# Cross-attention and routed FFN on one core: another order of the side work in a pipelined attention step

**Profiler page.** One profiled execution on the slowest core, in us unless ns is written; L12 is line 12 of the kernel. 1 busy time (PEld: TensorE's weight loads), 2 busy tenths in 40 slices (PEclk: granted clock), 3 DMA queues, 4 the chain that ended last, 5 costly groups with the idle time before them and its releaser, 6 DMA issues.

```text
span 2283.2 us, 76352 instructions
## 1 busy us (share of the span) xinstructions
PE 2031.5 (89%) x20269; PEld 1409.3 (62%) x20270; DVE 1570.6 (69%) x4770; ACT 1487.6 (65%) x3558; POOL 1385.6 (61%) x2121
## 2 busy tenths in 40 slices
PE   3889999999999998999999999999982999989997
PEld 3555556666656665656556655666551777768886
DVE  3577777877787778777777777777752666644443
ACT  2567777777777777777777777777760444435553
POOL 5346666666666666666666766666552455546655
PEclk8799999999999999999999999999995999999999
DMA  4676666666666666666666666666625899867784
GB/s 127 183 205 188 171 178 175 181 170 179 179 175 170 182 179 174 173 172 189 174 170 170 190 166 175 171 183 179 169 71 186 282 298 294 290 202 239 235 245 139
DMA packets 583280, 432.50 MB, mean 189 GB/s; under 512 B 434070, under 2 KB 507930, under 8 KB 582688
## 3 DMA queue, kind: packets, MB, share of 16 engines
q1 hardware_dynamic: 547872, 342.28, 54.7%
q0 software_dynamic: 30720, 84.99, 10.0%
q10 hardware_dynamic: 4608, 4.26, 0.6%
HBM read 235.18 MB, written 200.47 MB: 191 GB/s over the span
## 4 chain that ended last, share of the span: by engine, by line
PE 33%; SPq 30%; DMA 14%; issue 10%; DVE 5%; POOL 4%; ACT 2%; ACTq 1%; DVEq 0%; POOLq 0%
SPq L360 15%; PE mx_ps L714 11%; SPq L367 9%; DMA x_in<-in_x 7%; PE ms_ps L727 5%; DMA stack_dram<-kp 4%; SPq L375 4%; PE st_ps L706 3%; PE mx_ps L469 3%; PE o_ps L502 2%; PE ms_ps L551 2%; DMA stacks<-stack_dram 2%; PE o_ps L722 1%; PE ms_ps L530 1%; DVE mx L914 1%
## 5 line engine op out<-in xcount | busy, mean ns | idle before, releaser
L775 ACT ACTIVATE prob<-st_ps 128x512 f32<-128x512 f32 x1024 | 607.4, 601 | 383.9 <-PE st_ps L462 371.3
L914 DVE TENSOR_REDUCE mx<-mx_ps 128x4 f32<-128x512 f32 x1024 | 697.1, 686 | 183.7 <-PE mx_ps L469 182.8
L469 PE MATMUL mx_ps<-stacks 48*128 48x128 bf16 x4096 | 409.5, 222 | 85.8 <-DVE mx L914 44.7
L462 PE MATMUL st_ps<-stacks 50*128 50x128 bf16 x4096 | 407.3, 221 | 0.3 <-ACT prob L775 0.3
L469 PEld LDWEIGHTS mx_ps<-stacks 48*128 48x128 bf16 x4096 | 232.7, 95 | 255.7 <-DVE mx L914 95.9
L502 PE MATMUL o_ps<-prob,v_sb 128*32 128x256 f32 x4096 | 332.4, 397 | 0.9 <-ACT oT L766 0.9
L714 PE MATMUL mx_ps<-w_gu_sb,prob 128*128 x1152 | 301.6, 385 | 0.0
L1311 POOL DMA_INDIRECT rows_dram<-stacks x144 | 141.6, 983 | 150.0 <-DVE stacks L1113 139.0
L1119 DVE TENSOR_TENSOR prob<-prob,mx_ps 128x128 f32<-128x128 f32 x288 | 82.8, 288 | 217.6 <-ACT prob L856 212.9
L462 PEld LDWEIGHTS st_ps<-stacks 50*128 50x128 bf16 x4096 | 230.1, 95 | 3.8 <-issue 1.9
L851 ACT ACTIVATE prob<-st_ps 128x256 f32<-128x256 f32 x288 | 110.7, 384 | 154.6 <-PE st_ps L706 149.3
(11 more groups left out here) (199 smaller groups left out, 4708.1 us busy)
## 6 DMA issues: line engine op xcount, KB each, us to landing
stacks<-stack_dram SPq DMA_DIRECT2D x512, 192.0 KB
stacks<-rows_dram SPq DMA_DIRECT2D x144, 260.0 KB
stack_dram<-kp SPq DMA_DIRECT2D x128, 256.0 KB, 5.5
stack_dram<-qp SPq DMA_DIRECT2D x64, 384.0 KB, 5.4
stacks<-rows_dram SPq DMA_DIRECT2D x144, 132.0 KB
stacks<-base_dram SPq DMA_DIRECT2D x144, 128.0 KB
x_in<-in_x SPq DMA_DIRECT2D x64, 256.0 KB
c_in<-in_ctxT SPq DMA_DIRECT2D x64, 256.0 KB
```

Source lines behind the costliest of these rows:

```text
L462: return pe.matmul(st_ps[k % 2][:, i * P:(i + 1) * P], k_st[p][64 * h:64 * h + KROWS, u, j, :], q_st[p][64 * h:64 * h + KROWS, u, j, :], s ...
L469: return pe.matmul(mx_ps[k % 2][:, i * P:(i + 1) * P], q_st[p][64 * h:64 * h + ROWS, u, j, :], k_st[p][64 * h:64 * h + ROWS, u, j, :], sta ...
L775: nc.scalar.activation(prob[k % 4][:, :], st_ps[k % 2][:, :], ACT.Exp, scale=float(HALF) ** -0.5).then_inc(a_exp, 1)
L914: v.tensor_reduce(mx[:, u, c * CHUNK:(c + 1) * CHUNK], mx_ps[k % 2][:, :].rearrange("p (c n) -> p c n", c=CHUNK), AX.X, ALU.max).then_inc( ...
```

**Old kernel.**

- time, median of 3 (lowest to highest): 2286.72 us (2274.63 to 2287.14)
- the profiled execution's own time; its span: 2284.96 us; 2283.2 us
- busy over the span: PE, DVE, ACT, POOL: 89%, 69%, 65%, 61%
- busy in 800 to 1060 us: PE, DVE, ACT, POOL: 239.30, 203.55, 196.81, 173.88 us of 260
- granted TensorE clock in 800 to 1060 us: 1.00
- share of the DMA engines in 800 to 1060 us: 0.64
- two successive copies of h2T on ScalarE (one a step) start: 924.44 and 949.64 us
- in the chain of waits: one attend (L502 x8); one turn of outputs (L513 x4): 0.57 us; 0.44 us

**Reference program.**

```python
x = x + xattn(ctx_1024, layernorm(x))      # 128 sequences, 128 x 256; 16 heads of 16, each two score maps of 8
x = x + moe(layernorm(x))                  # 16 experts, top 2, and one shared expert

# xattn:  q = dec @ Wq.T; k = enc @ Wk.T; v = enc @ Wv.T
att = softmax(einsum("bhtd,bhnd->bhtn", q, k) * scale)        # 2 * 16 maps
att = att[:, :, 0] - lam * att[:, :, 1]
out = einsum("bhtn,bhnd->bhtd", att, v)

# moe:
shared = (silu(x @ ws_gate) * (x @ ws_up)) @ ws_down
scores = sigmoid(x @ gate_w.T)
topk_w, topk_idx = top_k(scores, 2); topk_w = 2.5 * topk_w / topk_w.sum()
routed = sum over the two experts of topk_w * (silu(x @ w_gate) * (x @ w_up)) @ w_down
return routed + shared
```

**Modification.** On bank M0 the order of users becomes values (slots 1, 2), logits (slot 4), shared down product (slots 8, 9), keys (slots 11, 14); it was logits (0), values (2, 4), shared down (7, 8), keys (11, 13). The transposes of the normed rows for the router go from slot 14 to 13, and ScalarE copies them in slot 14, the keys in slot 15. The ScalarE and VectorE work that follows from the logits moves with them: exponential at slot 5, `best_two` at 6, `choice` at 7 behind `shared_hidden`, `places` at 10, `positions` at 11. The first turn of outputs and its `combine` go one slot ahead, the statistics of the two inputs of a norm one slot back, and GpSimd's third scatter goes behind the residual.

```diff
@@ -35,8 +35,8 @@
 TOPK = 2
 
 
-COMBINE_AT = (9, 13)
-TURN_AT = (8, 12, 15)
+COMBINE_AT = (8, 13)
+TURN_AT = (7, 12, 15)
 
 
 class Step:
@@ -563,9 +563,9 @@
             def clear(it, bank, n):
 
                 a, b, d, r = it.plus(3), it.plus(1), it.plus(-1), it.plus(-2)
-                users = {"M0": (((a_e, 1, r, 1),), ((a_v, 1, b, 1),), ((a_dn, 1, r, 1),), ((a_k, 2, a, 2),)),
+                users = {"M0": (((a_v, 1, b, 1),), ((a_e, 1, r, 1),), ((a_dn, 1, r, 1),), ((a_k, 2, a, 2),)),
                          "M1": (((v_x, 1, a, 1),), ((v_sh, 1, r, 1),), ((v_q, 1, a, 1),), ((a_h, 1, d, 1),)),
-                         "TO": (((a_mT, 2, it, 2),), ((v_cb, 4, d, 4),), ((v_pf, 1, r, 1),), ((v_cb, 4, it, 1),),
+                         "TO": (((a_mT, 2, it, 2),), ((v_cb, 4, d, 4),), ((v_cb, 4, it, 1),), ((v_pf, 1, r, 1),),
                                 ((a_mT, 2, b, 1),), ((v_cb, 4, it, 2),), ((v_cb, 4, it, 3),))}[bank]
                 for i, user in enumerate(users):
                     if it.k is None or i == (n - 1) % len(users):
@@ -579,46 +579,40 @@
                     clear(it, "M1", 0)
                     wait(pe, a_n1, 2, a, 2)
                     turn(xn, M1, p_xT)
-                if k == 0 and do_r:
-                    clear(it, "M0", 0)
-                    wait(pe, a_h, 1, r, 1)
-                    logits().then_inc(p_lg, 1)
                 if k == 1 and do_c:
                     clear(it, "TO", 0)
                     turn_max(it, 1)
-                if k in (2, 4) and do_b:
+                if k in (1, 2) and do_b:
+                    if k == 1:
+                        clear(it, "M0", 0)
+                    mm = value(b, k - 1)
                     if k == 2:
-                        clear(it, "M0", 1)
-                    mm = value(b, k // 2 - 1)
-                    if k == 4:
                         mm.then_inc(p_v, 1)
                 if k in (3, 5) and do_r:
                     if k == 3:
                         clear(it, "M1", 1)
+                        wait(pe, a_h, 1, r, 1)
                     mm = gate_up(k // 2 - 1)
                     if k == 5:
                         mm.then_inc(p_su, 1)
                 if k == 3 and do_d:
                     clear(it, "TO", 1)
                     turn_out(d, 3)
-                if k == 6 and do_r:
-                    clear(it, "TO", 2)
-                    wait(pe, v_hot, 1, r, 1)
-                    flat = hot[:, :, :, :].rearrange("p u k e -> p (u k e)")
-                    pe.matmul(TO[:, 0:2 * E2], upper[:, :], flat, start=True, stop=True)
-                    pe.matmul(TO[:, 2 * E2:4 * E2], onesb[:, :], flat, start=True, stop=True).then_inc(p_pf, 1)
-                if k in (7, 8) and do_r:
-                    if k == 7:
+                if k == 4 and do_r:
+                    clear(it, "M0", 1)
+                    logits().then_inc(p_lg, 1)
+                if k in TURN_AT and do_c:
+                    h = TURN_AT.index(k)
+                    clear(it, "TO", (2, 5, 6)[h])
+                    turn_out(it, h)
+                if k in (8, 9) and do_r:
+                    if k == 8:
                         clear(it, "M0", 2)
                         wait(pe, v_sh, 1, r, 1)
-                    u = k - 7
+                    u = k - 8
                     mm = pe.matmul(M0[:, u * D:(u + 1) * D], sh_h[:, u * P:(u + 1) * P], ws_dn_sb[:, :], start=True, stop=True)
-                    if k == 8:
+                    if k == 9:
                         mm.then_inc(p_sd, 1)
-                if k in TURN_AT and do_c:
-                    h = TURN_AT.index(k)
-                    clear(it, "TO", (3, 5, 6)[h])
-                    turn_out(it, h)
                 if k in (9, 10) and do_a:
                     if k == 9:
                         clear(it, "M1", 2)
@@ -626,17 +620,23 @@
                     mm = project(0, (x_hi, x_lo), M1, k - 9)
                     if k == 10:
                         mm.then_inc(p_q, 1)
-                if k == 10 and do_b:
+                if k == 9 and do_r:
+                    clear(it, "TO", 3)
+                    wait(pe, v_hot, 1, r, 1)
+                    flat = hot[:, :, :, :].rearrange("p u k e -> p (u k e)")
+                    pe.matmul(TO[:, 0:2 * E2], upper[:, :], flat, start=True, stop=True)
+                    pe.matmul(TO[:, 2 * E2:4 * E2], onesb[:, :], flat, start=True, stop=True).then_inc(p_pf, 1)
+                if k == 11 and do_b:
                     clear(it, "TO", 4)
                     turn_max(b, 0)
-                if k in (11, 13) and do_a:
+                if k in (11, 14) and do_a:
                     if k == 11:
                         clear(it, "M0", 3)
                         wait(pe, g_cl, 1, a, 1)
-                    mm = project(1, (c_hi[a.par()], c_lo[a.par()]), M0, k // 2 - 5)
-                    if k == 13:
+                    mm = project(1, (c_hi[a.par()], c_lo[a.par()]), M0, (k - 11) // 3)
+                    if k == 14:
                         mm.then_inc(p_k, 1)
-                if k == 14 and do_d:
+                if k == 13 and do_d:
                     clear(it, "M1", 3)
                     wait(pe, a_n2, 2, d, 2)
                     for u in range(2):
...
@@ -778,30 +779,30 @@
                         wait(act, p_xT, 1, a, 1)
                         wait(act, p_q, 1, a)
                         nc.scalar.activation(rnd(x_hi[:, :, :]), M1[:, :], ACT.Copy).then_inc(a_x, 1)
-                    if k == 0 and do_r:
-                        wait(act, p_lg, 1, r, 1)
-                        wait(act, v_rt, RT, r)
-                        nc.scalar.activation(ez[:, :, 0], M0[:, 0:2 * E], ACT.Exp, scale=-1.0).then_inc(a_e, 1)
                     if k == 1 and do_d:
                         copy_out(d, 3)
                     if k == 1 and do_c:
                         copy_max(it, 1)
-                    if k == 2 and do_k:
+                    if k == 3 and do_b:
+                        wait(act, p_v, 1, b, 1)
+                        wait(act, p_pv, NCH, it)
+                        nc.scalar.activation(v_sb[b.par()][:, :].rearrange("p (u h d) -> p u h d", u=2,
+                                                                              h=HEADS)[:, :, :, 0:DH],
+                                             M0[:, :].rearrange("p (u h d) -> p u h d", u=2, h=HEADS),
+                                             ACT.Copy).then_inc(a_v, 1)
+                    if k == 4 and do_k:
                         wait(act, g_kr, 1, k2, 1)
                         nc.scalar.activation(kp[:, 1, :], k_rest[:, :], ACT.Copy).then_inc(a_kb, 1)
+                    if k == 5 and do_r:
+                        wait(act, p_lg, 1, r, 1)
+                        wait(act, v_rt, RT, r)
+                        nc.scalar.activation(ez[:, :, 0], M0[:, 0:2 * E], ACT.Exp, scale=-1.0).then_inc(a_e, 1)
                     if k == 6 and do_r:
                         wait(act, p_su, 1, r, 1)
                         wait(act, v_sg, 1, r)
                         nc.scalar.activation(sh_t[:, :], M1[:, 0:SW], ACT.Tanh, scale=0.5).then_inc(a_sh, 1)
                     if k in (5, 9, 13) and do_c:
                         copy_out(it, k // 4 - 1)
-                    if k == 5 and do_b:
-                        wait(act, p_v, 1, b, 1)
-                        wait(act, p_pv, NCH, it)
-                        nc.scalar.activation(v_sb[b.par()][:, :].rearrange("p (u h d) -> p u h d", u=2,
-                                                                              h=HEADS)[:, :, :, 0:DH],
-                                             M0[:, :].rearrange("p (u h d) -> p u h d", u=2, h=HEADS),
-                                             ACT.Copy).then_inc(a_v, 1)
                     if k == 6 and do_a:
                         wait(act, d_c, 16, a, 16)
                         wait(act, p_v, 1, b, 1)
@@ -810,7 +811,7 @@
                         wait(act, d_x, 16, xs, 16)
                         wait(act, p_xT, 1, xs)
                         norm(xs, x_in, mv1, nb1, xn, g_nb1, a_n1)
-                    if k == 9 and do_r:
+                    if k == 10 and do_r:
                         wait(act, p_sd, 1, r, 1)
                         wait(act, g_base, 1, r)
                         nc.scalar.activation(sh_o[:, :, :], M0[:, :], ACT.Copy).then_inc(a_dn, 1)
@@ -818,7 +819,7 @@
                         wait(act, p_q, 1, a, 1)
                         wait(act, d_qw, PW_Q, a)
                         nc.scalar.activation(qp[:, 0, :], M1[:, :], ACT.Copy).then_inc(a_q, 1)
-                    if k == 11 and do_b:
+                    if k == 12 and do_b:
                         copy_max(b, 0)
                     if k == 12 and do_d:
                         wait(act, p_hT, 1, d)
@@ -827,17 +828,17 @@
                     if k == 13 and do_a:
                         wait(act, v_q, 1, a, 1)
```

(39 more changed lines are left out.)

**Forecast.** TensorE was taken to set the pace in the attention loop; waits of 1.9 + 0.4 + 0.3 us make 2.6 us idle instead of 2.0, 37 us more over some 62 steps: 2322 us, range 2270 to 2362.

**Effect.** The edit cost 6.9% of the run time.

| | before | after |
|---|---|---|
| median, us (lowest to highest) | 2286.93 (2274.63 to 2291.86) | 2441.78 (2435.58 to 2452.04) |
| ratio to the kernel before, 95% interval | 1 | 1.0691 (1.0667 to 1.0714) |
| span of the profiled execution, us | 2283.2 | 2434.4 |

What follows compares the result with a forecast made beforehand.

Steps and rivals of the forecast that it cites:

- a step 0.6 us longer: Attention loop: TensorE's idle time rises from 2.0 to 2.6 us a step, on some 62 steps 37 us.
- sh_h is ready 4.0 us after TensorE starts slot 6: Shared down product: VectorE finishes sh_h after 4.0 us, TensorE's own way there takes 2.1 us, so it waits 1.9 us.
- The change removes no work on TensorE: Attention loop: TensorE's work stays as it was; the step changes by its waits, 0.6 us more idle time.
- TensorE waits 0.4 us for the transposes at slot 13: Normed rows' transposes: ScalarE's norm, behind an exponential and copy_max, ends 2.2 us after slot 12 starts; TensorE arrives after 1.8.
- The wait for the reductions goes: Maxima product waiting for VectorE's reductions, 0.77 us a step: x_in statistics at slot 2 and later routing remove about 0.7 us.
- 0.3 us of other waits: Attention loop: idle time of TensorE left over each step beside the new waits of 1.9 and 0.4 us.
- the 2.6 forecast: TensorE's idle time per step after the change: 1.9 + 0.4 + 0.3 left over = 2.6 us, instead of 2.0.

**Why the prediction had the direction and missed the size.**

The prediction was 2322 us in a range of 2270 to 2362; 2441.78 us was measured. It foresaw a step 0.6 us longer, all of it idle time of TensorE; the step became 2.53 us longer (25.55 to 28.08 us), of which 1.13 us are idle time and 1.40 us a slower TensorE. So the step that failed first is that TensorE's own work would take as long as before; the second is a wait at slot 12 that had no term.

**The main cause: sh_h comes too late for the shared down product at slot 8, and TensorE's clock falls behind the gap.** sh_h are the shared expert's hidden values, which VectorE makes in `shared_hidden`. VectorE runs `best_two`, the choice of the two experts (1.46 us), at slot 6 ahead of the reduction of slot 7 and of shared_hidden. TensorE reaches the down product before sh_h is there, stands 1.9 us at slot 8, and behind that the granted clock drops to 0.53 for some 3.5 us in the step looked at; the second half of the down product took 1.22 us there. With `copy_max`, ScalarE's copy of the transposed maxima (mxT), put back to slot 11, the kernel took 1.0425 times the time of before, with the gap and a clock of 0.94 still there; with best_two at slot 5 and shared_hidden at 6 on top, 0.9964. That is 4.6% of 2287 us, some 105 us, between two kernels that differ in VectorE's order alone (each ratio is to the kernel before, run beside it; the plain medians, 2395.6 and 2304.4 us, differ by 91 us). TensorE's busy time fell from 24.86 to 23.57 us a step between them, its idle time only from 2.70 to 2.25. That such a gap is enough to bring the clock down is shown on the kernel before: delaying shared_hidden there by two reductions of a constant tile made the wait 1.74 us, the clock 0.94 and the time 3.9% longer in one run, 1.29 of 1.77 us a step by slower matmuls.

**The second cause: copy_max behind the exponential of slot 12.** TensorE's turn of outputs at slot 12 uses the same bank and waits 0.87 us in every step. Put back alone, the copy took the ratio from 1.0691 to 1.0425, some 61 us; moved alone in the kernel before, it cost 1.7% (1.1 to 2.4). The late copy has a part in the lower clock too: with shared_hidden already moved ahead, putting the copy back took TensorE's waits for loads of the stacks (the operands of its score products) from 25.3 to 2.0 us in a stretch of 1000 us, the clock from 0.97 to 1.00 and TensorE's busy time from 24.21 to 23.54 us a step. With both causes mended the whole loss is gone, and the time is 0.4% under that of before. How the loss divides between them depends on which is undone first, since both hold slot 8.

Point by point:

- *sh_h is ready 4.0 us after TensorE starts slot 6, so the wait at slot 8 is 1.9 us.* Right, in the working as well as in the number: 4.05 us in the step looked at, and the waits at slot 8 sum to 67.1 us in 36 steps, 1.86 us. The trace names the loads of the stacks for part of it, as these came late too; with shared_hidden moved ahead alone the loads still held slot 8, the ratio was 1.0468, and the clock 0.97.
- *The change removes no work on TensorE, and the step grows by its idle time alone.* This is the step that failed. The instructions are the same, but the busy time was taken from rows at a clock of 1.00 and grew by 1.40 us a step (23.55 to 24.95) when the clock fell to 0.93: 87 us over 62 steps. In the kernel before, the gap of some 0.85 us in front of the same product was followed by the lower clock in 1 of 40 steps, so hardly anything there warned of it; that a longer gap could lower it had no term and no rival. The Trainium skill, TensorE: Matmul & The Clock Gate, section "What's actually happening", tells of a clock gate with two levels, 1.2 and 2.4 GHz, set by how busy the engine has been recently; the 0.53 and 0.54 behind the gaps agree with the lower one.
- *copy_max at slot 12 only delays the norm behind it, and TensorE waits 0.4 us for the transposes at slot 13.* Wrong place: the prediction counted the copy among what precedes the norm, but not the turn of outputs in the same slot, which may not write bank TO before the copy has read it. That wait, put at nothing, is 0.87 us, and behind it the transposes at slot 13 no longer wait at all.
- *The wait for the reductions goes (0.7 us).* Right as far as the traces can tell: VectorE's stand for x_in fell from 18.1 to 3.7 us in 260, and what the trace still names as a reduction is at slot 8, in all 13 cases between 400 and 1400 us.
- *0.3 us of other waits.* About right: bank TO at slot 1 took 0.23 us a step.

Worked through with what was measured: 1.86 at slot 8, 0.87 at slot 12 and a remainder of 0.40 make the 3.13 us idle, 1.13 more than before and 0.5 more than the 2.6 forecast; 1.40 us of slower work; 2.53 us on 62 steps are 157 us, and 155 were measured.

One experiment misled for a while. With copy_max back at slot 11, shared_hidden at slot 6 and best_two behind it at slot 7, the ratio was still 1.0261 at full clock, which looked like a third cost of the change; moving best_two to slot 5 showed that it was VectorE's crowding in slots 7 to 11, made by that edit.

Open: the loads that hold slot 8 end at times the trace does not show, so their share there is inferred from who is named. And what decides whether a gap is followed by a lower clock stays open: below are cases of the same length with and without it.

**What to carry to other kernels.**

When side work moves between slots, list for each new place everything that stands ahead of it on its own engine and every other user of the buffer it empties, in the same slot and not only the wait that the edit is about. A gap on the busiest engine is not priced by its length alone: here one of 1.9 us in place of 0.9 cost another 1.4 us a step in slower matmuls behind it. Where two things hold up the same instruction, undoing one uncovers the other and shows only a part of what both cost; undo both before calling either harmless.

**What the runs showed of the hardware.**

Between 400 and 1400 us, the granted clock was at its lower level within 6 us of the stand at the shared down product (slot 8, and slot 7 in the kernel before) in 30 of 35 steps of the changed kernel (mean stand 1.9 us), in 32 of 37 of the kernel before with shared_hidden delayed (1.74 us), in 31 of 36 of the changed kernel with copy_max back at slot 11 (1.7 us), in 13 of 36 with shared_hidden moved ahead alone (1.2 us), and in 1 of 40 of the kernel before (0.85 us). In the steps looked at it was then 0.50 to 0.60 over stretches of 2 to 3.5 us.

The length of the stand does not decide by itself. In the changed kernel one of 1.87 us was followed by 1.00; it and the stretches behind it are (columns: us, busy time of PE, PEld, DVE, ACT, POOL, granted clock, DMA share, GB/s):

```profile
964.10 0.67 PE L613 MATMUL ms_ps<-ws_dn_sb,sh_h 128*128 128x256 f32 x2 [1.87 <-DVE sh_h L953]
...
964.00:966.00 2.00, 1.90 (x21) 1.06 (x21) 1.93 (x6) 0.76 (x2) 0.14 (x1) 1.00 0.94 202
966.00:968.00 2.00, 2.00 (x23) 1.78 (x22) 1.62 (x6) 1.11 (x4) 0.48 (x2) 1.00 0.32 119
```

In the variant with copy_max at slot 11 and best_two at slot 5, a stand of 1.18 us at slot 1 (up to 910.51 us) was followed by 1.00, and another of 1.18 us at the same place (up to 444.89 us) by 0.54. The 0.81 us at the down product in the kernel before were followed by 1.00:

```profile
937.60:939.00 1.40, 1.37 (x12) 0.82 (x13) 1.40 (x10) 1.25 (x3) 1.22 (x3) 1.00 0.39 104
939.00:942.00 3.00, 3.00 (x38) 2.08 (x37) 2.86 (x10) 2.13 (x6) 1.08 (x3) 1.00 0.61 153
```

What tells the two kinds of gap apart was not tried.
